# Router exponentials that ride in a mixer's table session, in a macaron block on one core

## The chip, the cores and the metric

The kernel runs on one core of one Trainium2 chip. The metric is device time in microseconds of one execution, taken as the median of several runs. The engines are TensorE (PE; its weight loads are shown as PEld), VectorE (DVE), ScalarE (ACT), GpSimd (POOL) and SyncE (SP). Each has its own queue and works it off in the order written; they meet only at semaphores.

## The reference, cut to what matters

The input `x` is 8 batches of 512 tokens of 128 features. Three parts are added to it, each on a layer norm of the running `x`:

```python
x = x + 0.5 * ffn(layernorm(x))      # "macaron" half step, side 0
x = x + mixer(layernorm(x))          # a state space mixer
x = x + 0.5 * ffn(layernorm(x))      # the same ffn again, side 1

def ffn(xf):                                        # 64 experts of 32, top 8; 2 shared of 256
    probs = softmax(xf @ router_w + router_b)
    tw, ti = top_k(probs, 8); tw = tw / tw.sum()
    routed = sum_e cw[e] * (silu(xf @ W1[e] + B1[e]) @ W2[e] + B2[e])    # cw is tw at ti, else 0
    return routed + sum_s (silu(xf @ SW1[s] + SB1[s]) @ SW2[s] + SB2[s])

def mixer(u):
    z, xBC, dt = split(u @ W_in.T)
    xBC = silu(causal_conv4(xBC) + conv_b)
    dt = softplus(dt + dt_bias)                     # exp and ln
    y = scan(state = state * exp(dt * A) + dt * B x; y = C state + D x)
    return (rmsnorm(y * silu(z)) * norm_w) @ W_out.T
```

## The kernel before, in words

All of the work is cut into slots by a hand-written calendar. Each pass of the ffn over one batch is a *run*. There are 16 runs (`RUNS`, side 0 and side 1 mixed), and run r owns the 20 slots from 20r on. A slot is one block of 128 hidden units: first 4 blocks of the shared experts, then 16 of the routed ones (4 experts each). In slot n TensorE does `up(n)` (three matmuls, L349 to L351, the weight and activation split in a high and a low part), then whatever the mixers and routers have in this slot, then `down(n - 3)` (L363). The calendar has 320 slots, and every engine walks it in the same order: its own part of the block, then the mixers' steps, then the routers' steps. ScalarE does silu of the block (L513), VectorE multiplies routed blocks by their gates (L645, "gated").

There are 3 banks of PSUM for `up` and a ring of 6 for the hidden blocks. So `up(n)` waits until VectorE has gated block n - 3. Four more banks, a to d, are shared by everything else. Each is a queue of uses in the calendar's order: TensorE may not write the next use before the reader of the last has counted it as read (`bank_free`).

Bank b carries four things of each run. These are the transposes of its normed input (`xnT`, L331 `b_ps<-ident,r_xn`, read by ScalarE), its logits (L380, read by VectorE), the transposes of its gate weights (`cwT`, L331 `b_ps<-ident,cwq`, read by ScalarE) and the transposes of its finished rows (`ffn_yT`, L331 `b_ps<-ident,ffn_y`). The last are read by VectorE in the add to x, L697 `x_res<-b_ps,x_res`. Bank b also carries each mixer's small `sums`.

The table `RT` gives the slot of each router step, relative to the start of its run. Norm statistics stand at -17 and the normed rows `r_xn` (VectorE, L669) at -15. Their transposes follow at -13, the logits at -11, exp at -9, top 8 at -7 (VectorE, L685 to L694), `cwT` at -3. `ffn_y` (ScalarE, L541, the finished sum read from acc_ps) stands at 23 and `ffn_yT` at 24. `MT` does the same for the 8 mixers, relative to `anchor(b)`, which is 30, 60, 90 and so on: six fills of matmuls, each convolution fill with a first tap on ScalarE (`tap0`, L580) and three taps on VectorE (L749); softplus at 12 (ScalarE) and 13 (VectorE, L721 to L738); decays at 18. So the pattern of all engines repeats every 60 slots, four times in the middle of the kernel.

ScalarE holds one table set at a time, and silu is in another than exp. A router's exp is a session of its own: load exp (L524), exp (L526), load silu (L531). A mixer has two such sessions, softplus (L545 to L550) and decays (L553 to L562).

## Time and profile before

| | |
|---|---|
| median of 3 runs | 795.56 us (793.97 to 795.89) |
| profiled execution, its own time | 795.32 us |
| its span | 793.6 us |
| busy PE / PEld / DVE / ACT / POOL | 734.1 / 489.6 / 462.8 / 455.2 / 217.7 us |
| mean granted TensorE clock | 0.995 |
| chain that ended last, by engine | PE 69%, ACT 11%, DVE 11%, issue 3%, POOL 2%, DMA 2% |

TensorE is busy in 93% of the span and carries most of the chain that ended last. Busy time of a matmul is modelled past its last start, so two neighbours overlap in the timeline; the distance from one start to the next is what an operation takes from TensorE. Idle time is shown in brackets behind an instruction, with what ended it.

### The profile page before, as it was taken

Reading aid. Unit: us, or ns where it says so; the run is one execution under the profiler, and the core shown is the slowest. Engines: PE = TensorE matmul, PEld = TensorE weight load, DVE = VectorE, ACT = ScalarE, POOL = GpSimd, SP = SyncE. Lnnn points to the kernel's source line nnn. Section 1 sums busy time; section 2 is a strip of 40 time slices with the busy share of each in tenths; the row PEclk is TensorE's granted clock in tenths of the full one; section 3 lists DMA queues with packets and bytes.
Section 4 is the critical chain, followed back from the end, with each engine's and each line's share of the span. In section 5 each row is a group of like instructions: output and inputs, shape, how many; then the busy total and the mean of one; then the engine's idle time right before and its main releaser. Section 6 shows DMA issues by size and latency. Waiting matters only on the chain.

```text
span 793.6 us, 10586 instructions
## 1 busy us (share of the span) xinstructions
PE 734.1 (93%) x3088; PEld 489.6 (62%) x3088; DVE 462.8 (58%) x1233; ACT 455.2 (57%) x744; POOL 217.7 (27%) x380
## 2 busy tenths in 40 slices
...
GB/s 272 107 120 133 126 80 94 73 84 75 75 97 90 74 95 90 89 78 83 100 87 68 100 93 80 92 72 86 83 67 100 95 85 87 86 106 121 120 137 103
DMA packets 53706, 77.46 MB, mean 98 GB/s; under 512 B 17808, under 2 KB 17936, under 8 KB 53264
## 3 DMA queue, kind: packets, MB, share of 16 engines
...
## 4 chain that ended last, share of the span: by engine, by line
PE 69%; ACT 11%; DVE 11%; issue 3%; POOL 2%; DMA 2%; SPq 1%; DVEq 0%; POOLq 0%; ACTq 0%
PE acc_ps L363 26%; PE up_ps L350 7%; PE up_ps L349 7%; PE up_ps L351 7%; DVE hidden L645 3%; PE b_ps L331 3%; ACT up_ps L513 3%; PE d_ps L487 2%; PE b_ps L380 2%; PE c_ps L444 2%; PE acc_ps L367 2%; ACT L531 1%; ACT L524 1%; DVE gate_chan L749 1%; ACT L550 1%
## 5 line engine op out<-in xcount | busy, mean ns | idle before, releaser
L645 DVE TENSOR_TENSOR hidden<-up_ps,gates 128x512 f32<-128x512 f32 x256 | 173.2, 688 | 267.7 <-ACT up_ps L513 229.2
L363 PE MATMUL acc_ps<-hidden,w 128*128 128x512 f32 x640 | 328.3, 599 | 0.7 <-DVE hidden L645 0.6
L513 ACT ACTIVATE up_ps<-up_ps,small 128x512 f32<-128x512 f32 x256 | 168.1, 662 | 210.0 <-PE up_ps L351 209.7
L349 PE MATMUL up_ps<-xn_hi,w_hi 128*128 128x512 f32 x320 | 245.5, 767 | 12.9 <-DVE hidden L645 12.8
L350 PE MATMUL up_ps<-xn_lo,w_hi 128*128 128x512 f32 x320 | 127.6, 399 | 0.0
L363 PEld LDWEIGHTS acc_ps<-hidden,w 128*128 128x128 f32 x640 | 109.8, 191 | 28.6 <-issue 12.0
L351 PE MATMUL up_ps<-xn_hi,w_lo 128*128 128x512 f32 x320 | 127.4, 398 | 0.0
L349 PEld LDWEIGHTS up_ps<-xn_hi,w_hi 128*128 128x128 f32 x320 | 61.4, 192 | 92.7 <-issue 59.5
L350 PEld LDWEIGHTS up_ps<-xn_lo,w_hi 128*128 128x128 f32 x320 | 61.5, 192 | 70.2 <-issue 69.3
L351 PEld LDWEIGHTS up_ps<-xn_hi,w_lo 128*128 128x128 f32 x320 | 60.8, 190 | 14.5
L513 ACT ACTIVATE hidden<-up_ps,small 128x512 f32<-128x512 f32 x64 | 44.0, 688 | 40.7 <-PE up_ps L351 39.6
L873 POOL TENSOR_TENSOR xn_lo<-r_xT,xn_hi 128x512 fp32r<-128x512 f32 x16 | 20.9, 1306 | 92.1 <-ACT xn_hi L521 92.1
L912 POOL TENSOR_TENSOR dx_after<-tok,dt_after 128x256 f32<-128x256 f32 x24 | 15.0, 626 | 106.6 <-ACT tok L591 106.6
L882 POOL TENSOR_TENSOR probs<-probs,rest 128x256 f32<-128x256 f32 x16 | 11.7, 731 | 111.2 <-DVE rest L690 111.2
L749 DVE SCALAR_TENSOR_TENSOR gate_chan<-a_ps,small,gate_chan 128x511 f32<-128x511 f32 (+2 forms) x48 | 35.7, 744 | 2.7 <-ACT gate_chan L580 2.0
L487 PEld LDWEIGHTS d_ps<-dx,mix 128*128 128x128 f32 x256 | 33.6, 191 | 1.7
L899 POOL TENSOR_TENSOR seg_rhs<-dA,upto 128x512 f32<-128x512 f32 x32 | 32.5, 1043 | 0.0
L487 PE MATMUL d_ps<-dx,mix 128*128 128x64 f32 x256 | 32.0, 268 | 0.0
L914 POOL TENSOR_TENSOR dx<-tok,dt 128x256 f32<-128x256 f32 x32 | 21.4, 670 | 32.7 <-ACT tok L591 32.7
L784 DVE TENSOR_TENSOR mix<-seg,cb_mask 128x512 f32<-128x512 f32 x32 | 24.5, 765 | 1.1
L580 ACT ACTIVATE gate_chan<-a_ps,small 128x512 f32<-128x512 f32 x16 | 12.5, 778 | 21.5 <-PE a_ps L408 21.5
L861 POOL TENSOR_SCALAR r_var<-r_moments 128x4 f32<-128x4 f32 x16 | 3.1, 194 | 75.0 <-DVE r_moments L664 74.6
(165 smaller groups left out, 1115.1 us busy)
## 6 DMA issues: line engine op xcount, KB each, us to landing
...
```

The lines of the kernel that those rows point to most:

```text
L331: last = nc.tensor.transpose(o[:, t * P:(t + 1) * P], tile, m.ident[:, :])
L349: nc.tensor.matmul(o, wh, m.xn_hi[:, r % 2, :], start=True, stop=False)
L350: nc.tensor.matmul(o, wh, m.xn_lo[:, r % 2, :], start=False, stop=False)
L351: nc.tensor.matmul(o, wl, m.xn_hi[:, r % 2, :], start=False, stop=True).then_inc(s["up_ready"], 1)
L363: nc.tensor.matmul(m.acc_ps[:, :], m.w2[:, k * P:(k + 1) * P], m.hidden[:, n % RING, :], start=k == 0, stop=k == BLOCKS - 1).then_inc(s["d ...
L487: last = nc.tensor.matmul(d_ps[:, h * HD:(h + 1) * HD], m.mix[:, t % 2, h, :], m.dx[:, t % 2, h * HD:(h + 1) * HD], start=True, stop=True)
L513: nc.scalar.activation(o if is_routed(n) else m.hidden[:, n % RING, :], o, ACT.Silu, bias=m.small[:, C_B1 + block_of(n):C_B1 + block_of(n) ...
L645: nc.vector.tensor_tensor(m.hidden[:, n % RING, :], m.up_ps[n % UP_BANKS][:, :], m.gates[:, g % GATE_RING, :], ALU.mult).then_inc(s["gated ...
L749: nc.vector.scalar_tensor_tensor(m.chan[:, f - 2, back:], m.bank[bank][:, 0:SEQ - back], m.conv_w[:, f - 2, TAPS - 1 - back:TAPS - back], ...
L784: nc.vector.tensor_tensor(m.mix[:, t % 2, :, :], m.seg[:, t, :, :], m.cb_mask[:, t % 2, :].unsqueeze(1).to_broadcast([P, NH, P]), ALU.mult ...
L899: nc.gpsimd.tensor_tensor(m.seg_rhs[:, t, :, :], m.dA[:, t, :].unsqueeze(2).to_broadcast([P, NH, P]), m.upto[:, :].unsqueeze(1).to_broadca ...
L914: nc.gpsimd.tensor_tensor(by_head(m.dx[:, t % 2, :]), x_tok, heads(m.dt[:, t, :]), ALU.mult).then_inc(s["dx"], 1)
```

## The change

The change does five things.

1. A router's exp is placed by `exp_slot`. If one of the 16 mixer sessions lies 8 to 24 slots ahead of the run, and the run's input is ready 8 slots before that session, exp moves into the latest such session, after the mixer's own exps and ahead of the return to the silu table. The steps that lead up to it (statistics, r_xn, their transposes, logits, shift) keep their distance to exp and move with it. By the table this holds for runs 3 to 14; runs 0, 1, 2 and 15 keep a session of their own, 9 slots ahead. Relative to their run, exp is at -8 for runs 4, 7, 10 and 13, at -11 for runs 3, 6, 9 and 12 and at -21 for runs 5, 8, 11 and 14.
2. The copy `xn_hi`, which was made from bank b behind the copy `r_xT`, is now made from `r_xT` in SBUF at -10, and `xn_lo` with it; bank b is counted as read after the first copy.
3. The mixers start one slot later (anchors 31, 61, 91 and so on), while their softplus steps stay in the same slots as before.
4. `cwT` goes from -3 to -2.
5. `ffn_yT` goes from 24 to 25, and the store with it.

```diff
-SSM_FIRST, SSM_EVERY = 30, 30
+SSM_FIRST, SSM_EVERY = 31, 30
...
-RT = dict(stats=-17, moments=-17, rstd=-16, xn=-15, xnT=-13, logits=-11, peak=-11, shifted=-10, exp=-9,
-          top=-7, rest=-7, top_probs=-6, cwq=-5, cwT=-3, rows_out=0,
-          ffn_y=BLOCKS + LAG, ffn_yT=BLOCKS + LAG + 1, store=BLOCKS + LAG + 5)
+RT_EXP = dict(stats=-8, moments=-8, rstd=-7, xn=-6, xnT=-4, logits=-2, peak=-2, shifted=-1, exp=0)
+RT = dict(xn_hi=-10, top=-7, rest=-7, top_probs=-6, cwq=-5, cwT=-2, rows_out=0,
+          ffn_y=BLOCKS + LAG, ffn_yT=BLOCKS + LAG + 2, store=BLOCKS + LAG + 6)
+EXP_LEAD, EXP_EARLIEST, EXP_OWN = 8, 24, 9
...
+def exp_slot(r):
+    side, b = RUNS[r]
+    ready = anchor(b) + MT["out"] + (TPB - 1) * TILE_SLOTS if side else -LEAD
+    fits = [n for n in sessions() if EXP_LEAD <= run_start(r) - n <= EXP_EARLIEST and n + RT_EXP["stats"] >= ready]
+    return fits[-1] if fits else run_start(r) - EXP_OWN
...
             nc.scalar.activation(m.r_xT[:, r % 2, :], b_ps[:, :], ACT.Copy).then_inc(s["r_xT"], 1)
-            nc.scalar.activation(m.xn_hi[:, r % 2, :], b_ps[:, :], ACT.Copy).then_inc(s["b_read"], 1)
-        if rel == RT["exp"]:
+            act.wait_ge(*done(s["r_xT"], r))
+            act.sem_inc(s["b_read"], 1)
+        if rel == STEPS[r]["xn_hi"]:
+            nc.scalar.activation(m.xn_hi[:, r % 2, :], m.r_xT[:, r % 2, :], ACT.Copy).then_inc(s["xn_hi"], 1)
+        if rel == STEPS[r]["exp"] and EXP_SLOT[r] not in sessions():
...
         nc.scalar.activation(m.ln_u[:, :], m.exp_na[:, :], ACT.Ln, bias=1.0).then_inc(s["ln_u"], 1)
+        session_exps(anchor(b) + MT["exp"])
         nc.scalar.preload_act_table(ACT.Silu)
```

Since steps move by a table, the order of each queue shows what meets what. Three places are shown, each repeated four times (every 60 slots). Line numbers of the changed kernel are larger: L357 is the old L331, L375 to L377 are L349 to L351, L389 is L363.

TensorE, slots 104 and 105, first before: the finished rows of run 4 are transposed in slot 104.

```order
L349 MATMUL up_ps<-xn_hi,w_hi 128x512
L350 MATMUL up_ps<-xn_lo,w_hi 128x512
L351 MATMUL up_ps<-xn_hi,w_lo 128x512
L331 MATMUL b_ps<-ident,ffn_y 128x128 x4
L363 MATMUL acc_ps<-hidden,w 128x512 x2
L349 MATMUL up_ps<-xn_hi,w_hi 128x512
L350 MATMUL up_ps<-xn_lo,w_hi 128x512
L351 MATMUL up_ps<-xn_hi,w_lo 128x512
L363 MATMUL acc_ps<-hidden,w 128x512
```

The same place now, from the start of slot 105:

```order
L375 MATMUL up_ps<-xn_hi,w_hi 128x512
L376 MATMUL up_ps<-xn_lo,w_hi 128x512
L377 MATMUL up_ps<-xn_hi,w_lo 128x512
L357 MATMUL b_ps<-ident,ffn_y 128x128 x4
L357 MATMUL b_ps<-ident,r_xn 128x128 x4
L389 MATMUL acc_ps<-hidden,w 128x512
L375 MATMUL up_ps<-xn_hi,w_hi 128x512
L376 MATMUL up_ps<-xn_lo,w_hi 128x512
L377 MATMUL up_ps<-xn_hi,w_lo 128x512
L389 MATMUL acc_ps<-hidden,w 128x512
```

The transposes of run 4's finished rows have moved to slot 105, and the transposes of run 6's normed rows have come to stand right behind them, from slot 107. Both write bank b.

VectorE around these slots, before, from the statistics of run 6 on (slots 103 to 106). L697 is the reader of bank b:

```order
L659 BN_STATS r_stats<-x_res 128x6 x4
L664 BN_AGGR r_moments<-r_stats 128x2 x4
L645 TENSOR_TENSOR hidden<-up_ps,gates 128x512
L749 SCALAR_TENSOR_TENSOR gate_chan<-c_ps,small,gate_chan 128x511
L749 SCALAR_TENSOR_TENSOR gate_chan<-c_ps,small,gate_chan 128x510
L697 TENSOR_TENSOR x_res<-b_ps,x_res 128x512
L645 TENSOR_TENSOR hidden<-up_ps,gates 128x512
L749 SCALAR_TENSOR_TENSOR gate_chan<-c_ps,small,gate_chan 128x509
L669 TENSOR_SCALAR r_xn<-x_res,r_moments,r_rstd 128x128 x4
L645 TENSOR_TENSOR hidden<-up_ps,gates 128x512 x4
```

and now, from the last step of the mixer's time steps (L776 is the old L738, L707 is L669, L683 is L645, L787 is L749, L735 is L697):

```order
L776 TENSOR_TENSOR dA<-dt,a_neg 128x16
L707 TENSOR_SCALAR r_xn<-x_res,r_moments,r_rstd 128x128 x4
L683 TENSOR_TENSOR hidden<-up_ps,gates 128x512
L787 SCALAR_TENSOR_TENSOR gate_chan<-a_ps,small,gate_chan 128x509
L683 TENSOR_TENSOR hidden<-up_ps,gates 128x512
L787 SCALAR_TENSOR_TENSOR gate_chan<-c_ps,small,gate_chan 128x511
L787 SCALAR_TENSOR_TENSOR gate_chan<-c_ps,small,gate_chan 128x510
L735 TENSOR_TENSOR x_res<-b_ps,x_res 128x512
L683 TENSOR_TENSOR hidden<-up_ps,gates 128x512
L787 SCALAR_TENSOR_TENSOR gate_chan<-c_ps,small,gate_chan 128x509
```

The reader of the finished rows now stands behind r_xn of run 6, two gated blocks and three taps.

VectorE in slot 73 and 74, before: the time steps of a mixer, the top 8 of run 4, then the next gated block.

```order
L733 SCALAR_TENSOR_TENSOR dt<-dt_raw,ln_u 128x16
L738 TENSOR_TENSOR dA<-dt,a_neg 128x16
L685 MAX top<-probs 128x8 x4
L690 MATCH_REPLACE rest<-top,probs 128x64 x4
L692 TENSOR_REDUCE top_sum<-top 128x4
L694 RECIPROCAL top_inv<-top_sum 128x4
L645 TENSOR_TENSOR hidden<-up_ps,gates 128x512
L749 SCALAR_TENSOR_TENSOR gate_chan<-c_ps,small,gate_chan 128x511
L749 SCALAR_TENSOR_TENSOR gate_chan<-c_ps,small,gate_chan 128x510
L645 TENSOR_TENSOR hidden<-up_ps,gates 128x512
```

and now (L723 to L732 are the top 8, L707 is r_xn of run 5):

```order
L771 SCALAR_TENSOR_TENSOR dt<-dt_raw,ln_u 128x16
L776 TENSOR_TENSOR dA<-dt,a_neg 128x16
L723 MAX top<-probs 128x8 x4
L728 MATCH_REPLACE rest<-top,probs 128x64 x4
L730 TENSOR_REDUCE top_sum<-top 128x4
L732 RECIPROCAL top_inv<-top_sum 128x4
L707 TENSOR_SCALAR r_xn<-x_res,r_moments,r_rstd 128x128 x4
L683 TENSOR_TENSOR hidden<-up_ps,gates 128x512
L787 SCALAR_TENSOR_TENSOR gate_chan<-a_ps,small,gate_chan 128x509
L683 TENSOR_TENSOR hidden<-up_ps,gates 128x512
L787 SCALAR_TENSOR_TENSOR gate_chan<-c_ps,small,gate_chan 128x511
L787 SCALAR_TENSOR_TENSOR gate_chan<-c_ps,small,gate_chan 128x510
```

The normed rows of run 5 have come into slot 73 behind the top 8 of run 4; their transposes stand in slot 75 of TensorE. Ahead of this piece, slot 73 now has two taps of the mixer instead of one.

## Rows read from the trace of the kernel before

**Rows 1.** The page, part 1: busy time of each engine.
```profile
PE 734.1 (93%) x3088; PEld 489.6 (62%) x3088; DVE 462.8 (58%) x1233; ACT 455.2 (57%) x744; POOL 217.7 (27%) x380
```
**Rows 2.** Waits of TensorE: engine, line waited for, us in total, times, longest.
```profile
PE up_ps L349 <- DVE hidden L645: 12.8, 8, 1.8
PE b_ps L331 <- POOL cwq L888: 12.3, 7, 6.3
```
**Rows 3.** Groups by line, ScalarE: count, busy us, mean ns, idle before.
```profile
L524 ACT ACT_TABLE_LOAD x15 | 19.2, 1283 | 0.3
```
**Rows 4.** Timeline of TensorE, slots 76 to 77: start, us, operation, idle before.
```profile
185.11 0.51 PE L349 MATMUL up_ps<-xn_hi,w_hi 128*128 128x512 f32 x1 [1.36 <-DVE hidden L645]
...
189.41 0.50 PE L349 MATMUL up_ps<-xn_hi,w_hi 128*128 128x512 f32 x1 [1.76 <-DVE hidden L645]
...
192.49 0.63 PE L331 MATMUL b_ps<-ident,cwq 128*128 128x128 f32 x4 [1.40 <-POOL cwq L888]
```
**Rows 5.** Timeline of ScalarE, slots 71 to 73.
```profile
178.09 0.42 ACT L526 ACTIVATE probs<-logits 128x256 f32<-128x256 f32 x1
178.52 1.28 ACT L531 ACT_TABLE_LOAD   x1
...
183.57 0.66 ACT L513 ACTIVATE up_ps<-up_ps,small 128x512 f32<-128x512 f32 x1
```
**Rows 6.** Timeline of VectorE, slots 73 to 74.
```profile
184.36 0.69 DVE L645 TENSOR_TENSOR hidden<-up_ps,gates 128x512 f32<-128x512 f32 x1 [1.62 <-ACT up_ps L513]
184.97 0.74 DVE L749 SCALAR_TENSOR_TENSOR gate_chan<-a_ps,small,gate_chan 128x509 f32<-128x509 f32 x1
185.62 0.17 DVE L721 TENSOR_SCALAR u<-exp_na 128x16 f32<-128x16 f32 x1
...
186.92 0.60 DVE L685 MAX8 top<-probs 128x8 f32<-128x64 f32 x4
...
188.66 0.69 DVE L645 TENSOR_TENSOR hidden<-up_ps,gates 128x512 f32<-128x512 f32 x1
```
**Rows 7.** Timeline of TensorE, slots 100 to 104.
```profile
251.13 0.79 PE L349 MATMUL up_ps<-xn_hi,w_hi 128*128 128x512 f32 x1
...
253.13 0.79 PE L349 MATMUL up_ps<-xn_hi,w_hi 128*128 128x512 f32 x1
...
255.37 0.80 PE L349 MATMUL up_ps<-xn_hi,w_hi 128*128 128x512 f32 x1
...
256.94 0.79 PE L349 MATMUL up_ps<-xn_hi,w_hi 128*128 128x512 f32 x1
...
261.35 0.63 PE L331 MATMUL b_ps<-ident,ffn_y 128*128 128x128 f32 x4 [1.77 <-ACT ffn_y L541]
261.82 1.88 PE L363 MATMUL acc_ps<-hidden,w 128*128 128x512 f32 x4
```
**Rows 8.** Timeline of ScalarE, slots 102 to 104.
```profile
257.44 1.28 ACT L545 ACT_TABLE_LOAD   x1
...
260.52 0.69 ACT L541 ACTIVATE ffn_y<-acc_ps,half_sb 128x512 f32<-128x512 f32 x1
...
262.19 0.78 ACT L580 ACTIVATE gate_chan<-c_ps,small 128x512 f32<-128x512 f32 x1
```
**Rows 9.** Timeline of VectorE, slots 104 to 105.
```profile
263.66 0.69 DVE L645 TENSOR_TENSOR hidden<-up_ps,gates 128x512 f32<-128x512 f32 x1 [2.08 <-ACT up_ps L513]
264.26 1.52 DVE L749 SCALAR_TENSOR_TENSOR gate_chan<-c_ps,small,gate_chan 128x511 f32<-128x511 f32 x2
265.70 0.68 DVE L697 TENSOR_TENSOR x_res<-b_ps,x_res 128x512 f32<-128x512 f32 x1
...
267.89 1.11 DVE L669 TENSOR_SCALAR r_xn<-x_res,r_moments,r_rstd 128x128 f32<-128x128 f32 x4
```
**Rows 10.** Timeline of TensorE, slot 107.
```profile
269.15 0.63 PE L331 MATMUL b_ps<-ident,r_xn 128*128 128x128 f32 x4 [0.21 <-DVE r_xn L669]
```
**Rows 11.** Timeline of TensorE, slot 109 (router logits).
```profile
277.69 1.00 PE L380 MATMUL b_ps<-small,r_xT 128*128 128x64 f32 x8
```

More of the change, by code:

```diff
@@ L65 @@
 SEG_BANK = "cdac"
-MT = dict(stats=-5, moments=-5, rstd=-4, xn=-2, xnT=2, xT_lo=3, dt=6, neg_abs=7, exp=12, softplus=13,
-          time=13, sums=18, taps=[1, 1, 2], conv_silu=4, seg_rhs=[15, 15, 16, 16], seg=[18, 18, 18, 19],
+MT = dict(stats=-5, moments=-5, rstd=-4, xn=-2, xnT=2, xT_lo=3, dt=6, neg_abs=7, exp=11, softplus=12,
+          time=12, sums=18, taps=[1, 1, 2], conv_silu=4, seg_rhs=[15, 15, 16, 16], seg=[18, 18, 18, 19],
           decays=18, pre=20, mix=21, main=23, y=23, state_dec=21, yT=26, rms=27, out=28)
@@ L80, in anchor, with sessions, steps_of @@
     return SSM_FIRST + SSM_EVERY * b
+def sessions():
+    return sorted(anchor(b) + MT[name] for b in range(BATCHES) for name in ("exp", "decays"))
+def exp_slot(r):
[3 more added lines that the diff above has]
+    return fits[-1] if fits else run_start(r) - EXP_OWN
+EXP_SLOT = [exp_slot(r) for r in range(len(RUNS))]
+def steps_of(r):
+    early = {name: EXP_SLOT[r] - run_start(r) + at for name, at in RT_EXP.items()}
+    return dict(RT, **early)
+STEPS = [steps_of(r) for r in range(len(RUNS))]
 def runs_at(n):
-    return [(r, n - run_start(r)) for r in range(len(RUNS)) if RT["stats"] <= n - run_start(r) <= RT["store"]]
+    return [(r, n - run_start(r)) for r in range(len(RUNS)) if STEPS[r]["stats"] <= n - run_start(r) <= RT["store"]]
 def mixers_at(n):
@@ L382, in router @@
             last.then_inc(s["b_ready"], 1)
-        if rel == RT["cwT"]:
+        if rel == STEPS[r]["cwT"]:
             bank_free("b", "cwT", r)
@@ L542, in router, with router_exp, session_exps @@
                                  scale=0.5).then_inc(s["ffn_y"], 1)
+    def router_exp(r):
+        act.wait_ge(*done(s["shifted"], r))
+        nc.scalar.activation(m.probs[:, r % 2, :, :], m.logits[:, r % 2, :, :], ACT.Exp).then_inc(s["probs"], 1)
+    def session_exps(n):
+        for r in range(len(RUNS)):
+            if EXP_SLOT[r] == n:
+                router_exp(r)
     def softplus_exps(b):
@@ L556, in decays @@
                              b_ps[:, 0:3 * TPB * NH], ACT.Exp).then_inc(s["b_read"], 1)
+        session_exps(anchor(b) + MT["decays"])
         for t in range(TPB):
```

55 lines of the change are left out of this document (26 added, 29 removed).

## The prediction, made before the changed kernel ran

> **What bounds the kernel now.** I read the page's busy shares first. TensorE is busy in 734.1 of 793.6 us and no other engine passes 58% [rows 1]. So the time is TensorE's own work plus the time in which it stands still, and an edit counts only where it changes one of the two. The change alters the number of TensorE's operations nowhere. What is left are the stalls, so I read TensorE's waits next: `up` waits for gated blocks, bank b's transposes for POOL's gate weights [rows 2]. Then I went through the timeline of TensorE to place them. They repeat every 60 slots, four times. The largest knot is in slots 76 to 78 (and 136, 196, 256): idle 1.36, 1.76 and 1.40 us in one period [rows 4]. The modelled tails of the matmuls ahead hide some 0.2 to 0.3 us of each, so the knot costs 5.2 us, and 5.3 us as a mean of four since one of them is longer. The second is 1.77 us ahead of the finished rows in slot 104 [rows 7].
>
> The timelines of the other engines tell why the knot is there. ScalarE has a router's session (slot 71) and a mixer's (slot 72) back to back, four table loads with two short exps, so the silu of block 73 starts at 183.57 [rows 5]. VectorE gates block 73 at 184.36 and then has one tap, the time steps and the top 8 ahead of block 74, from 184.36 to 188.66 [rows 6].
>
> **Table loads.** 12 of the 16 routers ride, so 24 loads go, one each of L524 and L531 a time. A load is 1.283 us [rows 3], 1.30 from its start to the next row's start behind an exp [rows 5], so ScalarE is rid of some 31 us. ScalarE is not the bound, though. Only the loads of slot 71 hold TensorE up by much, and that is the knot: at most 4 x 5.3 = 21 us are to be had from them. What comes in their place has to be worked out.
>
> Rule against row: the trace shows 1.28 us for a load and the exp starting right behind it. The Trainium skill, "ScalarE: Activation LUTs", section "What ACT_TABLE_LOAD costs", counts another 1.38 us of drain at each switch of the set, 2.66 us in all. By that ScalarE would save 64 us, by the trace 31; the sum below uses neither, for it goes by TensorE's stalls.
>
> **Pieces for the replay.** An `up` with its `down` is 1.57 us (255.37 to 256.94), a fill on top makes 2.24 (253.13 to 255.37), so a fill is 0.67; an `up` is three matmuls of the same form, so 0.69, and a `down` 0.88. A slot with an output product is 2.00 (251.13 to 253.13); four transposes are 0.47 (261.35 to 261.82) [rows 7]. Logits take about 0.85 (1.00 with the modelled tail) [rows 11]. Since the first row of an `up` starts under the tail of the `down` ahead, `up` is through 1.1 us after its row's start. A softplus session starts 2.07 us after its slot's `up` row (255.37 to 257.44) and takes 3.08 (257.44 to 260.52) [rows 7, 8]; a riding exp adds 0.43 [rows 5]. Silu to gated is 0.79. On VectorE a gated block is 0.61, one tap 0.65, time steps 1.30, top 8 1.74 [rows 6]; two taps 1.44, the add to x 0.68, r_xn 1.11 alone and 1.02 with a row behind it [rows 9]. A reader's end to TensorE's start is 0.15 (269.00 to 269.15) [rows 9, 10].
>
> **Slots 72 to 75 now.** Zero is the row of `up(70)`. Slot 70 now holds a fill and the logits of run 4 (3.09), slot 71 an output (2.00), so `up(72)` starts at 5.09. The session starts at 7.16 and, with the riding exp, ends at 10.67. A first tap now stands behind it (0.67), so the silu of block 73 starts at 11.34 and its gating at 12.13. VectorE then has gated 0.61, two taps 1.44, time steps 1.30, top 8 of run 4 1.74 and r_xn of run 5 1.11: 6.20, until 18.33. TensorE reaches `up(75)` at 5.09 + 2.24 + 1.57 + 2.24 = 11.14 and, at 12.25, wants the transposes of run 5, which wait for r_xn: until 18.48. That is a stall of 6.2 us where none was. In its time ScalarE and VectorE catch up, the gate weights of run 4 are long ready (POOL now does them ahead of the mixer's four products), and the old knot is gone. Net: 6.2 - 5.3 = +0.9, four times +3.6. Bounds: if the session did not make VectorE late at all (gating 1.8 us after the row of `up(73)`, at 9.2), the stall would still be 3.3; with a microsecond of slip 7.2. I take 6.2, as every piece has its row.
>
> **Slots 102 to 105 now.** On before's own clock `up(102)` is through at 256.47. Then TensorE has a fill, a `down`, two `up` and another fill, until 260.07. The `down` of a new run waits for the finished rows to be read out of acc_ps. ScalarE ends its session at 260.50, now has the first tap (0.67) ahead of that read, and reads 261.19 to 261.88; TensorE goes on at 262.02. So this stall stays, at 1.9 us as before: the later slot of the finished rows doesn't spare it, since the `down` behind it waits for the same read. Two `down`, `up(105)` and the finished rows' transposes bring TensorE to 264.9. There the transposes of run 6's normed rows now come, in the same bank b. They wait until VectorE has read the finished rows, and that read stands behind a long row. The two taps wait for the first tap's end, 261.30 [rows 8], and start at 261.33; then taps 1.44, time steps 1.30, r_xn of run 6 1.02, gated 0.61, tap 0.65, gated 0.60, two taps 1.44, add to x 0.68: 269.07, and TensorE starts at 269.22. A stall of 4.3 us where before slot 105 had none, in slots 45, 105, 165 and 225: 4 x 4.3 = +17.2. Bounds: block 105 can't be gated before its silu, at about 265.5, and gating, two taps and the add (2.7) still stand ahead of the bank: at least 3.4. Above, a microsecond of slip gives 5.3. I take 4.3.
>
> The trace of before shows waits of this kind, for a bank's reader, only as short ones. The Trainium skill, "PSUM — Partial Sum Buffer", section "Summary: rules for kernel authors", tells to read PSUM in a different bank from the one that matmuls write, and to guard it by bank. That rule speaks against putting two uses of bank b into one slot. With a bank of its own for the finished rows, by the same pieces, the stall would be that for r_xn of run 6 alone, until 265.3, so 0.4.
>
> **Smaller terms.** The wait of run 6's transposes in slot 107, 0.21 idle and some 0.4 with the tail [rows 10], goes: 4 x 0.4 = -1.6. Lumped: ScalarE's single copy ahead of the first logits shortens the start by about a copy, `cwT` of runs 1, 2 and 15 comes a slot later, and without a router's session in slot 91 ScalarE is earlier for slots 92 to 97. I take -3, between 0 and -5. The riding exp in a decays session (0.43) falls into a session that waits for TensorE's products anyway, and costs nothing; without that cover it would be 8 x 0.43 = 3.4. The copy from SBUF in place of PSUM costs ScalarE next to nothing and is far from the path. SP's gate rows start a slot later, with four shared slots still between them and their first use: nothing.
>
> **Sum.** 17.2 + 3.6 - 1.6 - 3 = +16.2, on the profiled execution's own 795.3 (span 793.6, 1.7 around it): 811.5 us. The median shown is 795.56, so both bases agree. I predict 811.5.
>
> **Rivals.**
> 1. *The knot dissolves and leaves nothing (faster).* If VectorE gets through slot 73 before TensorE needs r_xn of run 5, the four knots are gained: 795.3 - 21.2 - 4.6 + 17.2 = 786.7. For it: 31 us of loads go. Against: it decides at 12.25 on the clock above, and even an unhindered VectorE has 6.2 us to do from 9.2 on. Chance 0.06. That every load counted in full, 795.3 - 30.8 = 764.5, needs ScalarE as the bound; chance 0.01.
> 2. *The bank is read soon (same).* If VectorE's read of bank b were no wait, 795.3 + 3.6 - 4.6 = 794.3. Against: the queue shows seven operations ahead of it. Chance 0.03.
> 3. *Only the bank stalls, the knot merely changes its place at its old price:* 795.3 + 17.2 - 4.6 = 807.9. Chance 0.09.
> 4. *Both stalls slip by a microsecond and hit the next step:* 795.3 + 4 x (5.3 + 7.2 - 5.3) - 4.6 = 819.5. Chance 0.10.
>
> My forecast has 0.71. The range goes from 803 to 819: below it are rivals 1 and 2, above it the tail of rival 4. A change of 0.3% (2.4 us) is what a measurement of this kernel can tell from none. Faster 0.07, same 0.03, slower 0.90.
>
> **What the profile after would show.** Right: about 24 table loads fewer; TensorE idle some 4 us ahead of L357 `b_ps<-ident,r_xn`, released by the add to x, in slots 45, 105, 165, 225; some 6 us idle ahead of the same line, released by r_xn, in slots 75, 135, 195, 255; no wait for `cwq` in the middle; the wait for `ffn_y` moved to a `down`, of the same size. Wrong: idle of TensorE ahead of these two under 2 us, or new waits in the decays sessions.

## The result and the profile after

The changed kernel takes 835.19 us (median of 4 runs, 833.81 to 835.7), the kernel before beside it 794.76 us (791.8 to 795.89). The ratio is 1.0511 with an interval of 1.0492 to 1.053. The prediction was 811.5 us with a range of 803 to 819: right in sign, too small by 24 us, and outside its range. The ratios here leave out one slow execution, 1104.17 us at a mean granted clock of 0.655, of the run e7_rides24, whose median is 807.32 without it.

All lines of the code stand lower in the changed kernel: the transposes are L357 (L331 before), `up` is L375 to L377, `down` L389, the first exp of a softplus session L583, the taps L787, `r_xn` L707, gated L683, the add to x L735, `seg_rhs` L936. The page of the changed kernel: busy us with their share of the span, then TensorE's busy tenths and its granted clock in 40 slices.

```profile
span 832.1 us, 10562 instructions
PE 745.5 (90%) x3088; PEld 496.7 (60%) x3088; DVE 473.1 (57%) x1233; ACT 422.3 (51%) x720; POOL 218.8 (26%) x380
...
PE   2999969997999699979996999799969997999997
...
PEclk9999989998999899989998999899989998999999
```

Against [rows 1], ScalarE lost 32.9 us of work and 24 table loads, as the change says. TensorE has the same 3088 matmuls, yet 11.4 us more busy time, and it stands idle for 86.6 us where it stood 59.5: 27.1 us more. The sum of the two, 38.5 us, is the growth of the span. The last two rows show both at once: the digit 8 of PEclk comes back eight times, each time beside a 6 or 7 of PE.

TensorE's waits in the changed kernel (what it waited for; us in total, times, longest):

```profile
PE b_ps L357 <- DVE r_xn L707: 32.6, 5, 8.6
PE b_ps L357 <- DVEq L737: 25.4, 4, 6.3
PE acc_ps L389 <- ACT ffn_y L568: 6.6, 4, 1.6
PE b_ps L357 <- POOL cwq L925: 6.3, 1, 6.3
```

The knot of [rows 4] is gone. In its place stand four waits of 6.0 us for `r_xn` (the fifth of 8.6 is the start of the kernel, before as after) and four of 6.35 for the reader of bank b. `ffn_y` now holds up a `down`, with 1.64 in place of the 1.77 of [rows 7].

**Slot 75.** TensorE's timeline in the changed kernel (start us, us, instruction, count, idle before it):

```profile
186.64 0.39 PE L377 MATMUL up_ps<-xn_hi,w_lo 128*128 128x512 f32 x1
193.03 1.09 PE L357 MATMUL b_ps<-ident,r_xn 128*128 128x128 f32 x4 [6.00 <-DVE r_xn L707]
193.91 1.91 PE L389 MATMUL acc_ps<-hidden,w 128*128 128x512 f32 x2
194.83 1.42 PE L375 MATMUL up_ps<-xn_hi,w_hi 128*128 128x512 f32 x1
196.04 0.63 PE L376 MATMUL up_ps<-xn_lo,w_hi 128*128 128x512 f32 x1
```

VectorE in the same stretch:

```profile
186.37 0.69 DVE L683 TENSOR_TENSOR hidden<-up_ps,gates 128x512 f32<-128x512 f32 x1 [1.68 <-PE acc_ps L389]
186.97 1.52 DVE L787 SCALAR_TENSOR_TENSOR gate_chan<-a_ps,small,gate_chan 128x511 f32<-128x511 f32 x2
188.41 0.17 DVE L759 TENSOR_SCALAR u<-exp_na 128x16 f32<-128x16 f32 x1
...
189.71 0.60 DVE L723 MAX8 top<-probs 128x8 f32<-128x64 f32 x4
...
191.43 1.45 DVE L707 TENSOR_SCALAR r_xn<-x_res,r_moments,r_rstd 128x128 f32<-128x128 f32 x4
...
194.65 1.52 DVE L787 SCALAR_TENSOR_TENSOR gate_chan<-c_ps,small,gate_chan 128x511 f32<-128x511 f32 x2
```

and GpSimd:

```profile
191.29 0.72 POOL L919 TENSOR_TENSOR probs<-probs,rest 128x256 f32<-128x256 f32 x1 [6.44 <-DVE rest L728]
...
193.32 4.03 POOL L936 TENSOR_TENSOR seg_rhs<-dA,upto 128x512 f32<-128x512 f32 x4
```

This is the queue that the prediction wrote down: gated, two taps, time steps, top 8, `r_xn`, 6.5 us in a row, and TensorE, free at 186.87, is let go at 193.03. The four rows of `r_xn` take 1.45 us here, not 1.11: the first of them starts 0.14 us behind the product `probs<-probs,rest` on GpSimd and takes 0.66.

**Slot 105.** TensorE, then VectorE, then GpSimd in the changed kernel:

```profile
268.13 1.98 PE L389 MATMUL acc_ps<-hidden,w 128*128 128x512 f32 x4 [1.64 <-ACT ffn_y L568]
...
270.65 0.60 PE L357 MATMUL b_ps<-ident,ffn_y 128*128 128x128 f32 x4
277.60 1.12 PE L357 MATMUL b_ps<-ident,r_xn 128*128 128x128 f32 x4 [6.35 <-DVEq L737]
278.50 1.92 PE L389 MATMUL acc_ps<-hidden,w 128*128 128x512 f32 x2
```

```profile
267.53 1.53 DVE L787 SCALAR_TENSOR_TENSOR gate_chan<-a_ps,small,gate_chan 128x511 f32<-128x511 f32 x2 [2.28 <-ACT gate_chan L618]
...
270.18 0.18 DVE L776 TENSOR_TENSOR dA<-dt,a_neg 128x16 f32<-128x16 f32 x1
270.27 3.32 DVE L707 TENSOR_SCALAR r_xn<-x_res,r_moments,r_rstd 128x128 f32<-128x128 f32 x4
273.51 0.68 DVE L683 TENSOR_TENSOR hidden<-up_ps,gates 128x512 f32<-128x512 f32 x1
...
276.80 0.68 DVE L735 TENSOR_TENSOR x_res<-b_ps,x_res 128x512 f32<-128x512 f32 x1
```

```profile
270.44 4.07 POOL L936 TENSOR_TENSOR seg_rhs<-dA,upto 128x512 f32<-128x512 f32 x4 [4.44 <-DVE dA L776]
```

Four rows of `r_xn` take 3.32 us here, against 1.11 in [rows 9]. They start 0.09 us behind the last time step, and `seg_rhs`, four products of some 1.02 us on GpSimd that wait for the same step, starts 0.17 us after them. Over the whole kernel, the view of one tile (duration in ns: least, median, most) says in the changed kernel

```profile
L707 DVE TENSOR_SCALAR r_xn<-x_res,r_moments,r_rstd x64: 333/342/1078, 7.3 to 767.7; 128x128 f32<-128x128 f32 x64
```

and in the kernel before

```profile
L669 DVE TENSOR_SCALAR r_xn<-x_res,r_moments,r_rstd x64: 315/342/348, 7.4 to 729.2; 128x128 f32<-128x128 f32 x64
```

Before, no `r_xn` ran beside `seg_rhs`; now four groups do. The gated block and the taps, which read PSUM, keep their durations beside it (0.68 at 273.51; 1.52 for two taps at 194.65).

**The clock.** Stretches of the changed kernel (stretch in us, length, busy us of PE, PEld, DVE, ACT and POOL, granted clock, DMA share, GB/s):

```profile
180.00:191.90 11.90, 7.03 (x25) 4.21 (x23) 9.73 (x39) 7.69 (x13) 1.82 (x3) 1.00 0.24 69
191.90:198.80 6.90, 5.77 (x12) 3.45 (x13) 5.11 (x11) 1.80 (x3) 5.31 (x9) 0.51 0.25 76
198.80:205.00 6.20, 6.20 (x37) 4.91 (x36) 2.71 (x5) 3.45 (x6) 0.61 (x1) 1.00 0.00 0
...
273.80:280.60 6.80, 3.00 (x7) 1.92 (x8) 3.65 (x6) 0.60 (x1) 0.71 (x1) 0.50 0.26 77
```

TensorE's clock is at 2.4 GHz, falls to 1.2 GHz within each of the eight long waits, and stays there for 6.8 us. The work in that stretch runs at half speed: `up` at 196.04 has 0.43 us to the next start where 0.23 is usual. Of the first stretch TensorE works 5.77 us, of the second 3.00, so half of that is lost: 2.9 and 1.5 us, eight places, 17.6 us. The kernel before had two falls of 3.4 us in its middle (from 161.7 and from 557.7), some 3.4 us of loss.

### The profile page after: what moved, and what is told of

Same layout as the page of the kernel before. It is cut to its first block, busy times and chain, and to the rows that moved or that the text cites. A ratio compares the mean times of both kernels' runs of the same rounds, so it can differ in the third digit from the quotient of the medians.

```text
span 832.1 us, 10562 instructions
## 1 busy us (share of the span) xinstructions
PE 745.5 (90%) x3088; PEld 496.7 (60%) x3088; DVE 473.1 (57%) x1233; ACT 422.3 (51%) x720; POOL 218.8 (26%) x380
## 4 chain that ended last, share of the span: by engine, by line
PE 75%; DVE 12%; SPq 4%; ACT 4%; issue 3%; DMA 2%; POOL 0%; DVEq 0%; ACTq 0%; POOLq 0%
PE acc_ps L389 28%; PE up_ps L375 8%; PE up_ps L376 8%; PE up_ps L377 8%; SPq L317 4%; PE d_ps L513 3%; PE b_ps L357 3%; DVE hidden L683 3%; DVE gate_chan L787 2%; DVE r_xn L707 2%; PE b_ps L406 2%; PE c_ps L470 2%; PE acc_ps L393 2%; PE a_ps L504 1%; PE a_ps L495 1%
## 5 line engine op out<-in xcount | busy, mean ns | idle before, releaser
L389 PE MATMUL acc_ps<-hidden,w 128*128 128x512 f32 x640 | 337.9, 615 | 7.8 <-ACT ffn_y L568 6.6
L683 DVE TENSOR_TENSOR hidden<-up_ps,gates 128x512 f32<-128x512 f32 x256 | 175.3, 687 | 261.9 <-ACT up_ps L539 215.8
L375 PE MATMUL up_ps<-xn_hi,w_hi 128*128 128x512 f32 x320 | 252.7, 790 | 0.0
L389 PEld LDWEIGHTS acc_ps<-hidden,w 128*128 128x128 f32 x640 | 112.3, 195 | 39.1 <-issue 13.6
L377 PE MATMUL up_ps<-xn_hi,w_lo 128*128 128x512 f32 x320 | 128.0, 400 | 0.0
L375 PEld LDWEIGHTS up_ps<-xn_hi,w_hi 128*128 128x128 f32 x320 | 62.9, 197 | 78.8 <-issue 63.4
L377 PEld LDWEIGHTS up_ps<-xn_hi,w_lo 128*128 128x128 f32 x320 | 61.2, 191 | 14.9
L357 PE MATMUL b_ps<-ident,r_xn 128*128 128x128 f32 x64 | 14.2, 363 | 58.0 <-DVE r_xn L707 32.6
L357 PEld LDWEIGHTS b_ps<-ident,r_xn 128*128 128x128 f32 x64 | 9.7, 183 | 62.2 <-issue 35.3
L787 DVE SCALAR_TENSOR_TENSOR gate_chan<-a_ps,small,gate_chan 128x511 f32<-128x511 f32 (+2 forms) x48 | 35.6, 742 | 11.0 <-ACT gate_chan L618 10.4
L936 POOL TENSOR_TENSOR seg_rhs<-dA,upto 128x512 f32<-128x512 f32 x32 | 32.4, 1041 | 19.1 <-DVE dA L776 19.1
L546 ACT ACTIVATE r_xT<-b_ps 128x512 f32<-128x512 f32 x16 | 9.5, 594 | 51.2 <-PE b_ps L357 51.2
L964 POOL TENSOR_SCALAR mean_sq<-sum_sq 128x1 f32<-128x1 f32 x32 | 7.5, 234 | 96.4 <-ACT square L636 95.4
## 6 DMA issues: line engine op xcount, KB each, us to landing
x_res<-in_x SPq DMA_DIRECT2D x1, 1536.0 KB, 13.9
```

The costliest lines, as they stand in the source:

```text
L357: last = nc.tensor.transpose(o[:, t * P:(t + 1) * P], tile, m.ident[:, :])
L375: nc.tensor.matmul(o, wh, m.xn_hi[:, r % 2, :], start=True, stop=False)
L377: nc.tensor.matmul(o, wl, m.xn_hi[:, r % 2, :], start=False, stop=True).then_inc(s["up_ready"], 1)
L389: nc.tensor.matmul(m.acc_ps[:, :], m.w2[:, k * P:(k + 1) * P], m.hidden[:, n % RING, :], start=k == 0, stop=k == BLOCKS - 1).then_inc(s["d ...
L683: nc.vector.tensor_tensor(m.hidden[:, n % RING, :], m.up_ps[n % UP_BANKS][:, :], m.gates[:, g % GATE_RING, :], ALU.mult).then_inc(s["gated ...
L787: nc.vector.scalar_tensor_tensor(m.chan[:, f - 2, back:], m.bank[bank][:, 0:SEQ - back], m.conv_w[:, f - 2, TAPS - 1 - back:TAPS - back], ...
```

## The experiments

All ratios are to the kernel before, run beside the variant on the same chip; its medians there lie between 793.97 and 796.11 us. So small differences between runs on different chips are read from the ratios.

### The neighbour on GpSimd, and the rows' slot

e1_poolwait holds `seg_rhs` of every second mixer back until `r_xn` is done:

```diff
+                if t == 0 and b % 2 == 0:
+                    pool.wait_ge(*done(s["r_xn"], 3 + 3 * (b // 2)))
```

> The changed kernel, with one wait more: GpSimd starts the four seg_rhs products of mixers 0, 2, 4 and 6 only once r_xn of runs 3, 6, 9 and 12 is done. Theory: three of the four r_xn instructions there take 1.07 us and not 0.34 because a seg_rhs product of GpSimd (1.03 us) runs beside each; TensorE waits for the bank behind them. Expected: those r_xn at 0.34 us each, the wait of the r_xn transposes in slots 45, 105, 165 and 225 down from 6.35 us idle to about 4.1, and 835.2 - 4 x 2.2 = 826.4 us; some 820 if the granted clock then also stays at 2.4 GHz in these four places (1.5 us each). Rival: the long r_xn has another cause (its input, the clock); then the instructions stay at 1.07 us and the time at 835.

Measured: 832.85 us, 1.0465 (1.0448 to 1.0481). The mechanism did what was expected of it, the time did not. `r_xn` takes 1.11 us again and the wait for bank b is 4.1 us:

```profile
270.27 1.11 DVE L707 TENSOR_SCALAR r_xn<-x_res,r_moments,r_rstd 128x128 f32<-128x128 f32 x4
```

```profile
PE b_ps L357 <- DVEq L737: 16.6, 4, 4.1
```

But falls of the clock turn up in four more places, among them this one, in the same view of stretches:

```profile
164.60:168.00 3.40, 2.67 (x21) 2.45 (x20) 2.48 (x8) 0.66 (x1) 0.00 (x0) 1.00 0.43 102
168.00:171.40 3.40, 3.40 (x6) 1.34 (x5) 0.00 (x0) 0.78 (x1) 0.00 (x0) 0.50 0.28 65
```

No long wait stands ahead of it: TensorE had twelve matmuls of 128x4 and then waited 0.73 us. The two falls of the kernel before stand behind the same twelve matmuls, with waits of 0.88 and 0.34 us. Its timeline at the first of them, with `down` at half speed:

```profile
161.18 0.51 PE L406 MATMUL a_ps<-xT_hi,wc_hi 128*128 128x512 f32 x1 [0.88 <-DVEq L808]
...
162.19 1.91 PE L363 MATMUL acc_ps<-hidden,w 128*128 128x512 f32 x2
```

Also, with the bank's waits over sooner, more of TensorE's work falls into the half-clock stretches that begin in them. Half of its busy time in all such stretches is 26.5 us in e1 and 17.6 in the changed kernel. These 8.9 us more nearly cancel the 8.8 by which the bank's four waits got shorter. What is left, 2.3 us, can't show the worth of the neighbour. Why the falls behind the twelve matmuls are absent from the changed kernel stays open.

e2_rows24 puts the finished rows' transposes back where they were:

```diff
-          ffn_y=BLOCKS + LAG, ffn_yT=BLOCKS + LAG + 2, store=BLOCKS + LAG + 6)
+          ffn_y=BLOCKS + LAG, ffn_yT=BLOCKS + LAG + 1, store=BLOCKS + LAG + 5)
```

> The changed kernel, with the transposes of finished rows back at 24 (and the store at 28). Theory: the transposes of r_xn in slots 45, 105, 165, 225 wait for bank b, whose reader (the add to x) stands behind two gated blocks and three taps; one slot earlier it stands behind one gated block and one tap. Expected: the read ends 2.0 us earlier (taps 1.44 and gated 0.60 less), 835.2 - 4 x 2.0 = 827 us, the idle time before the r_xn transposes about 4.3 us. Rival: the wait is for r_xn itself; then nothing changes (835).

Measured: 833.45 us, 1.0466 (1.0449 to 1.0484). The same edit was run a second time on another chip, with another expectation:

> The changed kernel with finished rows' transposes and their store one slot earlier again (LAG + 1, LAG + 5), all else as changed. Theory (r_xn's transposes in slots 45, 105, 165, 225 wait for VectorE's reading of bank b, which stands behind r_xn and a gated step): the reading now stands ahead of r_xn on VectorE, so TensorE waits for r_xn itself, which in the trace of the changed kernel ends at 270.27 + 3.32 = 273.6, some 4 us ahead of 277.6; less the 0.7 us that VectorE's reading pushes in, 3.3 us less in four places, 13 us. Shorter waits would also spare half of the clock's falls there, up to 6 us. Sum 835.2 - 13 - 6 = about 816 us, 822 without the clock. Rival (the shift of the mixers against the routers costs in many places and the bank is one of few): 830 to 837.

Measured: 834.06 us, 1.0493 (1.0471 to 1.0514). Both miss the time. The wait falls from 6.35 to 4.29, as the first expected, and not to 3: `r_xn` still takes 3.32 us beside `seg_rhs`, and the add to x stands behind it, a gated block and a tap, where the second expectation had it ahead of `r_xn`. TensorE needs that add before the next transposes may use the bank. The 2 us are given back by the clock as in e1: the same four more falls, and half of TensorE's busy time at half clock is 26.7 us. The wait for `ffn_y`, 1.7 us, is as long as before and stands ahead of the transposes again.

### The clock

e3_filler puts 24 matmuls that nobody reads ahead of each of the eight waiting transposes, into the bank of the next `up`. So it does extra work, and TensorE isn't idle there:

```diff
+FILLER = 24
...
+        for i in range(FILLER):
+            nc.tensor.matmul(m.up_ps[n % UP_BANKS][:, :], m.w1_hi[:, k * P:(k + 1) * P],
+                             m.xn_hi[:, (n // BLOCKS) % 2, :], start=True, stop=True)
```

> The changed kernel, with 24 superfluous matmuls of 128x512 (0.23 us each at 2.4 GHz, 5.5 us in all, written to the up bank that the next block overwrites) ahead of each of the eight transposes of r_xn that wait for 6.0 to 6.4 us. They fit into the wait, so no operation of the kernel proper comes later for them. Theory: the granted clock falls to 1.2 GHz for 6.8 us in each of the eight places because TensorE stands idle there, and this costs 4 x (2.85 + 1.5) = 17 us. Expected: granted clock near 1.0 in these places and 835.2 - 17 = 818 us. Rival 1: the fall has nothing to do with the idle time; then the eight falls stay and the time is 835 or more. Rival 2: the falls cost nothing since they lie in the waits; then they go and the time stays 835.

Measured: 821.18 us, 1.0317 (1.0301 to 1.0332). A kernel with 192 matmuls more is 14.0 us faster. All eight falls are gone. The core's span and mean granted clock, 0.966 in the changed kernel, are now

```profile
core 0: 820.5 us, clock 0.994
```

and of the wait for bank b this is what remains:

```profile
PE b_ps L358 <- DVEq L750: 2.9, 4, 0.7
```

The rest of it lies under the filler: from the end of the last matmul ahead of the filler to the transposes of `r_xn` it is still 6.2 us in slot 75 and 6.5 in slot 105. So the waits for VectorE are what they were, and the clock is what changed. Its price is more than 14 us. By the starts of the `up` rows, slots 45 and 46 together take 1.47 us less and slots 75 to 77 together 2.75 us less (means of four periods), 16.9 in the eight places. Three new short falls in slots 67, 127 and 247, behind the twelve 128x4 matmuls, take some 5 us back.

e6_fillwait adds e1's wait to the filler (16 matmuls in place of 24 where the wait is shorter). It asks what e1 could not tell.

> The kernel of e3_filler with the wait of e1_poolwait added: superfluous matmuls keep TensorE busy in the eight waits (16 of them in slots 45, 105, 165, 225, where the wait is shorter, 24 in the others), and GpSimd's seg_rhs products start behind r_xn. Theory: with the granted clock held up in these places, the 2.2 us that each shorter r_xn row saves comes through: 821.2 - 8.8 = 812.4 us (e1_poolwait alone got 2.4 us, since the clock fell in four new places of slot 67, 127 and so on). Rival: the saving is lost anyway; then 819 us or more.

Measured: 810.26 us, 1.0188 (1.0172 to 1.0205), and no fall is left in the trace. The ratio is 0.0129 lower than e3's, some 10 us. By the starts of the `up` rows, slot 45 and its three likes take 6.79 us in place of e3's 9.00. So with the clock held, `seg_rhs` beside `r_xn` costs 2.2 us each time, 8.8 in four, as the rows say; this is the part of e1's saving that the clock had hidden. The rest of the 10 us is e3's three short falls, which this kernel mostly doesn't have. Why it lacks them isn't shown.

### Which rides, and where

e4_near lets a router ride only 8 to 12 slots ahead, so that runs 5, 8, 11 and 14 have sessions of their own again:

```diff
-EXP_LEAD, EXP_EARLIEST, EXP_OWN = 8, 24, 9
+EXP_LEAD, EXP_EARLIEST, EXP_OWN = 8, 12, 9
```

> The changed kernel, with sessions up to 12 slots ahead allowed (24 before): runs 5, 8, 11 and 14, which rode 21 slots ahead, have a session of their own 9 slots ahead again, with all their steps. Theory: TensorE's wait of 6.0 us for r_xn of these runs in slots 75, 135, 195, 255 goes, and with it the fall of the clock (2.85 us each); VectorE's row in slot 73 (gated, two taps, time steps, top 8) remains and holds gated(74) until some 2.8 us after TensorE wants it in slot 77. Expected: 835.2 - 36 + 11 + 1 = 811 us. Rival: the old knot comes back at its old price, 5.3 us each: 821 us.

Measured: 831.91 us, 1.0453 (1.0438 to 1.0469). A miss by 20 us. The wait of slot 75 is gone, but TensorE runs into the next ones. In e4's list of waits:

```profile
PE up_ps L375 <- DVE hidden L683: 11.0, 4, 2.7
...
PE a_ps L357 <- DVEq L846: 9.2, 7, 2.3
```

and seven falls of 3.4 and four of 6.8 us are in the trace. The expectation had priced what goes and not what is late next.

e5_norides keeps the rest of the change and lets nobody ride (`EXP_EARLIEST` 0).

> The changed kernel with no rides: every router has a session of its own 9 slots ahead. What is left is the rest of the change: mixers one slot later, xn_hi from SBUF, cwT and the finished rows' transposes one slot later. Theory: the rides make the two new waits, but the shift of the mixers against the routers costs something by itself, since a router's session in slot 91 then stands right ahead of the mixer's steps of slots 92 and 93 (e4_near: slot 93 took 6.3 us, before 4.5). Expected: 800 to 810 us. Rival: the whole loss comes from the rides; then 795 us as before.

Measured: 836.7 us, 1.0529 (1.0511 to 1.0547), a miss by 27 us and more. So the shift of the mixers by a slot, with their softplus left where it was and the gate weights and rows a slot later, costs as much without any ride. Its trace has many small waits in place of a few long ones: `up` for gated blocks 17.6 us in 8 times, `r_xn` in slot 107 four times 2.6, a mixer's `mix` 10.9 us in 5 times, and twelve falls. In slot 107, too, `r_xn` stands behind the time steps and beside `seg_rhs`. Against the kernel before, TensorE is idle for 22.8 us more and busy for 18.0 us more; half of its work in the twelve stretches at half clock is 21.7 us. So not quite half of the loss is the clock. I can't put a price on each wait; the run says only that taking the rides away from this calendar doesn't mend it.

e7_rides24 asks the opposite: all twelve rides, with mixers, gate weights and finished rows at their old distances. It is v1_lead8, below, with 24 for `EXP_EARLIEST`.

> This is v1_lead8 with one number changed: a router's exp may ride in a mixer's session 8 to 24 slots ahead of its run (v1: exactly 8), so runs 3, 5, 6, 8, 9, 11, 12 and 14 ride too, while mixers and finished rows stand where they stood before the change. Theory (an early ride is what costs, at the bank above all): in slots 104, 164, 224 and 44 TensorE reaches the transposes of r_xn right behind those of finished rows at 257.9 in v1's trace, and bank b is read by VectorE only at 261.64 + 0.68, so some 4.4 us are waited, four times: 17.6 us. In slots 74, 134, 194, 254 the r_xn rows now stand in the slot ahead of the mixer's time steps, not behind them as in the changed kernel, and end about 1.3 us after TensorE asks for them: 5.2 us. Granted clock falling in the four longer waits: 1.5 us each, 6 us. Sum 781.7 + 17.6 + 5.2 + 6 = about 810 us. Rival (the rides are free and the shift of mixers and rows is what costs, as e5_norides with its 836.7 could be read): within 5 us of v1, 778 to 787.

Measured: 807.69 us, 1.0149 (1.0119 to 1.0179). The theory's 810 holds and the rival falls. TensorE's two waits, in e7's timeline:

```profile
186.84 0.63 PE L357 MATMUL b_ps<-ident,r_xn 128*128 128x128 f32 x4 [0.93 <-DVE r_xn L707]
...
269.39 0.90 PE L357 MATMUL b_ps<-ident,r_xn 128*128 128x128 f32 x3 [4.52 <-DVEq L737]
```

They were expected at 1.3 and 4.4. So the early rides are dear for bank b (slots 104 and so on), in either calendar: against v1_lead8, which differs in them alone, they cost some 25 us. In slot 74 they are nearly free, if `r_xn` stands a slot ahead of the mixer's time steps. In the changed kernel both share slot 73: `r_xn` stands 6 slots ahead of the decays session that the exp rides in, and that one moved from slot 78 to 79 while the time steps stayed at 73.

e9_xn_ahead tests this in the changed kernel itself. It moves `r_xn`, and the `rstd` that feeds it, one slot ahead and nothing else:

```diff
-RT_EXP = dict(stats=-8, moments=-8, rstd=-7, xn=-6, xnT=-4, logits=-2, peak=-2, shifted=-1, exp=0)
+RT_EXP = dict(stats=-8, moments=-8, rstd=-8, xn=-7, xnT=-4, logits=-2, peak=-2, shifted=-1, exp=0)
```

> The changed kernel with one step moved: every router's r_xn one slot earlier (rstd in the slot of stats), so that on VectorE it stands ahead of the mixer's time steps and the top-two search instead of behind them; rides, mixers and finished rows all as changed. Theory (what costs is where r_xn stands in VectorE's queue): in the trace of the changed kernel r_rstd is ready at 184.85, VectorE is idle from 184.7 to 186.4, so r_xn ends at about 186, ahead of TensorE's asking at 186.9, and the 6.16 us of slots 75, 135, 195, 255 go with the half-clock stretches behind them: 9.0 us x4 = 36. In slots 105 (x4) r_xn leaves the neighbourhood of GpSimd's seg_rhs; VectorE reads bank b at about 273.5 to 274.2 in place of 276.8 to 277.5: 3.3 us x4 = 13. Against it, the work of ScalarE and VectorE that slots 76 to 79 must wait for, now that nothing holds TensorE ahead of them, comes back in part: up to the 5.3 us x4 = 21 that the kernel before lost there, of which I take half. Sum 835 - 49 + 11 = about 797 us, 786 to 807. Rival (as in e4_near, TensorE only runs into the next wait): 820 to 832.

Measured: 800.13 us (median of 5 runs), 1.0075 (1.0058 to 1.0092). 35 of the 40 us are gone. Waits of e9:

```profile
PE b_ps L357 <- DVEq L737: 13.0, 4, 3.2
PE up_ps L375 <- DVE hidden L683: 9.4, 5, 2.3
PE b_ps L357 <- DVE r_xn L707: 8.6, 1, 8.6
```

The wait for `r_xn` is left only at the start, and `r_xn` no longer meets `seg_rhs`:

```profile
L707 DVE TENSOR_SCALAR r_xn<-x_res,r_moments,r_rstd x64: 334/341/350, 7.4 to 730.7; 128x128 f32<-128x128 f32 x64
```

What comes back is part of the old knot, 2.29 us in slot 77 (9.4 in all), as expected. The clock is 0.987, with six falls of 3.4 us: two begin 1.1 to 1.3 us behind the bank's wait of 3.2, three behind the twelve 128x4 matmuls, and one follows right on that wait of slot 77:

```profile
184.50:187.90 3.40, 1.11 (x3) 0.28 (x3) 3.23 (x20) 0.72 (x2) 1.01 (x3) 1.00 0.12 36
187.90:191.30 3.40, 3.40 (x15) 3.09 (x15) 3.36 (x6) 1.89 (x3) 3.40 (x7) 0.50 0.51 115
```

### Versions with rides exactly 8 slots ahead

v1_lead8 takes of the change only what the waits allow: the old distances of mixers and rows, gate weights prepared one slot earlier (`cwq` at -6), and rides exactly 8 slots ahead, which only runs 4, 7, 10 and 13 have. Against the changed kernel:

```diff
-SSM_FIRST, SSM_EVERY = 31, 30
+SSM_FIRST, SSM_EVERY = 30, 30
...
-RT = dict(xn_hi=-10, top=-7, rest=-7, top_probs=-6, cwq=-5, cwT=-2, rows_out=0,
-          ffn_y=BLOCKS + LAG, ffn_yT=BLOCKS + LAG + 2, store=BLOCKS + LAG + 6)
-EXP_LEAD, EXP_EARLIEST, EXP_OWN = 8, 24, 9
+RT = dict(xn_hi=-10, top=-7, rest=-7, top_probs=-6, cwq=-6, cwT=-3, rows_out=0,
+          ffn_y=BLOCKS + LAG, ffn_yT=BLOCKS + LAG + 1, store=BLOCKS + LAG + 5)
+EXP_LEAD, EXP_EARLIEST, EXP_OWN = 8, 8, 9
...
-MT = dict(stats=-5, moments=-5, rstd=-4, xn=-2, xnT=2, xT_lo=3, dt=6, neg_abs=7, exp=11, softplus=12,
-          time=12, sums=18, taps=[1, 1, 2], conv_silu=4, seg_rhs=[15, 15, 16, 16], seg=[18, 18, 18, 19],
+MT = dict(stats=-5, moments=-5, rstd=-4, xn=-2, xnT=2, xT_lo=3, dt=6, neg_abs=7, exp=12, softplus=13,
+          time=13, sums=18, taps=[1, 1, 2], conv_silu=4, seg_rhs=[15, 15, 16, 16], seg=[18, 18, 18, 19],
```

> The kernel before, with one part of the change alone: the exps of runs 4, 7, 10 and 13 ride in the softplus session 8 slots ahead of their run (with all the steps that lead to them), xn_hi is made from SBUF at -10, and the step cwq comes one slot earlier (-6), ahead of the mixer's four seg_rhs products on GpSimd. Mixers at 30, 60 and so on, cwT at -3, ffn_yT at 24, all other runs with a session of their own. Theory: the knot of before in slots 76 to 78 (5.3 us, four times) comes from four table loads in a row; without two of them block 73 is gated 2.6 us earlier and the knot shrinks to about 1 us. Expected: 796 - 17 = 779 us. Rival: VectorE's own row (time steps, top 8) makes the knot, not the loads; then 790 to 796 us.

Measured: 781.74 us, 0.9837 (0.9816 to 0.9859). Of the knot of [rows 4] one wait of 1.4 us is left in slot 77; from the `up` of slot 75 to that of 79 it takes 13.6 us where before took 16.7. That is 12.3 us for four, nearly all of the 13.9 gained. The four rides, the copy from SBUF and the earlier `cwq` come together here, and 1.40 us of the old knot was a wait for `cwq`; the run doesn't tell their shares apart. One short fall of the clock is left. v1's page:

```profile
span 779.9 us, 10578 instructions
PE 733.0 (94%) x3088; PEld 488.1 (63%) x3088; DVE 464.1 (60%) x1233; ACT 444.6 (57%) x736; POOL 217.3 (28%) x380
```

v2_soft is v1 with the softplus session and the time steps of every second mixer one slot later, to spare the wait for `ffn_y`.

> The kernel of v1_lead8, and the softplus session of mixers 0, 2, 4 and 6 (which no router rides) one slot later, behind the reading of the finished rows out of acc_ps. Theory: TensorE's wait of 1.9 us for ffn_y in slots 44, 104, 164 and 224 is made by that session standing ahead of it on ScalarE. Expected: 4 x 1.9 = 7.6 us less than v1_lead8, some 771 us. Rival: the session then delays the first silus of the next run by as much, and nothing is gained.

Measured: 805.22 us, 1.0135 (1.0109 to 1.016): 34 us off. The four waits of 1.76 for `ffn_y` did go, and VectorE's queue got late instead. In v2's timeline of VectorE (`r_xn` is L711 there):

```profile
265.31 0.69 DVE L687 TENSOR_TENSOR hidden<-up_ps,gates 128x512 f32<-128x512 f32 x1 [4.62 <-ACT up_ps L543]
...
270.84 2.60 DVE L711 TENSOR_SCALAR r_xn<-x_res,r_moments,r_rstd 128x128 f32<-128x128 f32 x4
```

`r_xn` is late behind the time steps and meets `seg_rhs` again, TensorE stands 5.36 us in slot 107, and the clock falls there for 6.8 us. One slot brought back a late `r_xn`, its neighbour on GpSimd and the fall of the clock.

v3_rows_later is v1 with the rows' transposes one slot later and a mixer's `stats`, `moments` and `rstd` one slot later (-4, -4, -3).

> v1_lead8 with finished rows' transposes one slot later (LAG + 2, store LAG + 6) and, so that the first mixer still finds its rows, a mixer's stats, moments and rstd one slot later (-4, -4, -3). Theory: the wait for ffn_y, 1.76 us in each of slots 44, 104, 164 and 224 of v1, falls on the down products of the same slot instead or is covered by a slot of TensorE's work of 1.56 us: 6 to 7 us less, 775 us. Rival: finished rows then stand in slot 105 ahead of r_xn on VectorE and the moved stats crowd slots 86 and 88; what is won is given back there: 780 to 786 us.

Measured: 779.48 us, 0.9805 (0.9785 to 0.9825). The wait for `ffn_y` didn't go, it only passed to the `down` of the slot (1.68 us), as it did in the changed kernel; the 7 us hoped for aren't there. Its interval overlaps v1's, so which of the two is faster stays open. Both are faster than the kernel before, by 1.6% and 2.0%.

## Why the prediction was wrong

**Right.** The 24 loads went. The knot of slots 76 to 78 went. The wait in slot 75 was put at 6.2 us and is 6.16, with the same queue on VectorE. That it agrees so closely is luck in part: VectorE's row took 6.5 us where 6.20 was put, `r_xn` being 0.34 longer beside GpSimd, while TensorE arrived 0.5 us behind the row's start where 0.12 was put. The wait for `ffn_y` stayed. A wait for bank b came in slots 45, 105, 165 and 225, released by the add to x. The small terms were put at -4.6; the 27.1 us more of idle time, less the new waits of 24.0 and 25.4, plus the old knot's idle time of 18.1 (four times 1.36 + 1.76 + 1.40), leave -4.2. No run takes these terms one by one.

**The term of the bank was mis-sized.** It was 4.3 us, four times 17.2. It is 6.35 idle, 6.5 from the transposes' end to the next start, so 25.9 in all. The step that failed is "r_xn of run 6 1.02": it took its duration from [rows 9], where GpSimd was idle beside it. Here it was 3.32, and 3.24 to the next row's start. These 2.2 us are the whole difference, and they also put the term outside the bound of 5.3 that a microsecond of slip was to cover. The first row took 0.34, the other three 1.06 to 1.08 each. The trace tells a wait from a slower pace: each of the three ends 0.08 us behind the end of the `seg_rhs` product that runs beside it, and in slot 75 the row of 0.66 ends 0.08 us behind the end of the 0.72 us product of `probs`. So such a row lasts until its neighbour is done, however long that one is. e1 and e6 show the cost by taking the neighbour away, e9 by moving `r_xn` away.

The Trainium skill, "SBUF — State Buffer", section "Who interferes with whom", describes this: VectorE and GpSimd share a port pair, tensor_scalar can take it, and whichever comes first holds it for the whole instruction. The trace agrees for `seg_rhs` and `probs`, with 0.34 us for the first `r_xn` and up to 1.08 for those behind. It does not for every neighbour: in the kernel before, rows of `r_xn` lie beside a 128x4 operation of 1.01 us on GpSimd (`rstd`) and none takes over 0.35. By that rule `r_xn` beside four products had to be priced as one row of its own and three that each wait out a product; from the rows here that is an estimate of 9 us more in the sum.

**The clock was not in the sum at all.** No term asked what TensorE's standing still does to the work behind it. The prediction named waits of 4 and 6 us, eight of them, and priced each as if the work after it ran at full speed. [Rows 4] show the work at full clock behind waits of 1.4 to 1.8, which proved nothing for waits four times as long. In the trace each of the eight is followed by half-speed work, 17.6 us by its rows, less the 3.4 that the kernel before already paid. e3 gives 16.9 us back in the eight places by filling the waits, 14.0 in all.

The Trainium skill, "TensorE: Matmul & The Clock Gate", section "HAM oscillation — how this bites in real kernels", tells of a loop whose wait lowers the clock in every turn. The trace agrees, with a fall to 1.2 GHz in each of the eight long waits.

**The account.** Predicted +16.2; the bank +8.7; the clock +17.6 - 3.4; a remainder of -0.6: 38.5 us, which is what the span grew by. The two costs of the clock, 14.2 by stretches and 11.4 by busy time, don't quite agree, probably as the ends of matmuls are modelled. e3 bears out the first: its 16.9 in the eight places stands against their 17.6.

**The rivals.** Rival 4 was the nearest in its size and wrong in its mechanism: slot 75 did not slip, and the bank's read came 2.2 us late for a reason that it didn't name. Rival 2 fell with the 6.35 us of the bank, rival 3 with slot 75. Rival 1 needed VectorE to be in time in slot 73. That it wasn't is a matter of one slot for one step, as e9 shows: of the 40 us, 35 hang on where `r_xn` stands in VectorE's queue. The early rides keep a price of their own, the bank's wait, which e9 still has with 3.2 us and e7 with 4.5. What stays open is e5: why the shifted calendar without rides loses as much through many small waits.
